# Overflow edges as full 128-row one-hot products with the other tile's half masked

### What is the reference?

```python
# layer 0
msg = relu(x[src] + edge_attr)
agg = segment_sum(msg, dst)
h = relu((x + agg) @ W1 + b1) @ W2 + b2
h = batch_norm(x + h)
# layer 1 (self loops added to the edges; norm = dis[row] * dis[col])
h = x @ W.T + b
out = relu(segment_sum(norm * h[row], col))
# layer 3 (self loops added too)
h = x @ W_conv
out = (segment_sum(norm * h[row], col) + b_conv) @ W_lin + b_lin
# around each layer
x = layernorm(x + layer(x))
```

### What was edited?

The one-hot of the overflow edges is built for both tiles of a pair at once, as two 128x128 matrices over all 128 partitions. dlB gets a column for each tile, preset to -1 in the partitions of the other tile, so that its rows in the one-hot are zero. The products then take 128 partitions of the one-hot and of the gathered rows. In layer 0, layer 1 and layer 3:

```diff
-        dlB = sb(ctx, "dlB", [P, PAIRS])
+        dlB = sb(ctx, "dlB", [P, NT])
...
+                    V.memset(dlB[:], -1.0)
...
-                        step(V.tensor_copy(dlB[to, :], B[to, 2, :, h]))
+                        step(V.tensor_copy(dlB[to, :].rearrange(two, u=2)[:, :, h], B[to, 2, :, h]))
...
+        iota_pair = iota[:].rearrange("p (o n) -> p o n", o=1).to_broadcast([P, 2, P])
+
+        def overflow_keys(k):
+
+            return dlB[:, bass.ds(k * 2, 2)].rearrange("p (u o) -> p u o", o=1).to_broadcast([P, 2, P])
+
...
-                        V.tensor_scalar(ohB[:, h, :], iota[:], dlB[:, bass.ds(q * 2 + h, 1)], None, ALU.is_equal)
+                        V.tensor_tensor(ohB[:, h, :, :], iota_pair, overflow_keys(q * 2 + h), ALU.is_equal)
...
-                        mm(o, ohB[half_, u // 2, :], pB[half_, u // 2, 0, :], start=False, stop=False)
-                        mm(o, ohB[half_, u // 2, :], pB[half_, u // 2, 1, :], start=False, stop=True
+                        mm(o, ohB[:, u // 2, u % 2, :], pB[:, u // 2, 0, :], start=False, stop=False)
+                        mm(o, ohB[:, u // 2, u % 2, :], pB[:, u // 2, 1, :], start=False, stop=True
...
-                            V.tensor_scalar(ohB[:, u // 2 % 2, :], iota[:], dlB[:, bass.ds(r * (G // 2) + u // 2, 1)],
-                                            None, ALU.is_equal).then_inc(ohB_in, 1)
+                            V.tensor_tensor(ohB[:, u // 2 % 2, :, :], iota_pair, overflow_keys(r * (G // 2) + u // 2),
+                                            ALU.is_equal).then_inc(ohB_in, 1)
...
-                        mm(psA[u % 2][:, :], ohB[half_, h % 2, :], gB[half_, h, :], start=False,
+                        mm(psA[u % 2][:, :], ohB[:, h % 2, u % 2, :], gB[:, h, :], start=False,
...
-                            V.tensor_scalar(ohB[:, u // 2, :], iota[:], dlB[:, bass.ds(r * (G // 2) + u // 2, 1)], None,
+                            V.tensor_tensor(ohB[:, u // 2, :, :], iota_pair, overflow_keys(r * (G // 2) + u // 2),
                                             ALU.is_equal)
...
-                        mm(to, gB[half_, h, :], ohB[half_, h, :], start=False, stop=True).then_inc(agg_done, 1)
+                        mm(to, gB[:, h, :], ohB[:, h, u % 2, :], start=False, stop=True).then_inc(agg_done, 1)
```

More of the change, by code:

```diff
@@ L693, in build @@
             ohA = sb(s, "ohA", [P, Q, P], F32R)
-            ohB = sb(s, "ohB", [P, 2, P], F32R)
+            ohB = sb(s, "ohB", [P, 2, 2, P], F32R)
             hs = sb(s, "hs", [P, Q, D])
@@ L990, in sums @@
                         t = Q * q + u
-                        half_ = slice((u % 2) * HALF, (u % 2 + 1) * HALF)
                         pe.wait_ge(loA, t + 1)
@@ L1269, in build @@
             ohA = sb(s, "n2_ohA", [P, Q, P])
-            ohB = sb(s, "n2_ohB", [P, 2, P])
+            ohB = sb(s, "n2_ohB", [P, 2, 2, P])
             ln = Norm(s, "n2", Q)
@@ L1402, in sums @@
                     def sums(t, u, r):
-                        h, half_ = u // 2, slice((u % 2) * HALF, (u % 2 + 1) * HALF)
+                        h = u // 2
                         pe.wait_ge(oh_in, t + 1)
@@ L1583, in build @@
             ohA = sb(s, "n4_ohA", [P, G, P])
-            ohB = sb(s, "n4_ohB", [P, G // 2, P])
+            ohB = sb(s, "n4_ohB", [P, G // 2, 2, P])
             aT = sb(s, "n4_aT", [HID, 2, P])
```

### What did one profiled run look like?

How to read it: one execution, slowest core, us unless ns; L and a number is a source line. 1 busy time by engine, 2 the same in 40 slices (tenths; PEclk the granted TensorE clock), 3 DMA queues, 4 the chain that set the end, 5 groups by cost and what they waited for, 6 DMA issues and landing times. The chain is left out here.

```text
span 1980.0 us, 32055 instructions
## 1 busy us (share of the span) xinstructions
PE 1647.6 (83%) x6701; PEld 1044.4 (53%) x6701; DVE 1484.0 (75%) x3106; ACT 714.0 (36%) x1412; POOL 1305.3 (66%) x1597
## 2 busy tenths in 40 slices
PE   4712899999999999758888886988887999968886
PEld 2311677777777676546666663222222777744443
DVE  8875677776878676378888882777787988847777
ACT  6902344444444443223343432433432333311100
POOL 4607556556565553289999994777773777777775
PEclk9855899999999999879999996999998999988889
DMA  1005335444353441155555553444442111124444
GB/s 39 0 6 170 111 109 166 123 129 148 112 162 113 144 128 65 43 170 186 180 190 182 184 180 100 145 146 145 147 140 68 50 49 50 49 82 144 143 142 137
DMA packets 152316, 236.41 MB, mean 119 GB/s; under 512 B 30371, under 2 KB 61715, under 8 KB 152272
## 3 DMA queue, kind: packets, MB, share of 16 engines
q1 hardware_dynamic: 119568, 169.01, 25.5%
q0 software_dynamic: 32704, 66.92, 12.3%
HBM read 203.24 MB, written 68.20 MB: 137 GB/s over the span
## 5 line engine op out<-in xcount | busy, mean ns | idle before, releaser
L1029 PE MATMUL psU<-w2p,gT 128*128 128x512 f32 x960 | 245.4, 406 | 22.8 <-DVE gT L882 22.6
L1019 PE MATMUL psG<-hT,w1p 128*128 128x512 f32 x960 | 245.1, 405 | 6.0 <-DVE hT L877 6.0
L818 POOL TENSOR_TENSOR S<-S,sq 128x512 f32<-128x512 f32 x80 | 106.7, 1333 | 197.3 <-ACT sq L977 194.1
L1255 PE MATMUL n_psU<-wt_parts,n_xT 128*128 128x512 f32 x960 | 233.7, 392 | 0.0
L1029 PEld LDWEIGHTS psU<-w2p,gT 128*128 128x128 f32 x960 | 176.7, 190 | 72.0 <-DVE gT L882 27.5
L1019 PEld LDWEIGHTS psG<-hT,w1p 128*128 128x128 f32 x960 | 177.8, 190 | 66.4 <-issue 26.5
L1255 PEld LDWEIGHTS n_psU<-wt_parts,n_xT 128*128 128x128 f32 x960 | 181.0, 189 | 37.4
L1072 DVE BATCH_NORM_STATS2 n_st<-n_y 128x6 f32<-128x512 f32 x240 | 165.0, 688 | 2.9
L1104 DVE TENSOR_SCALAR n_x<-n_x,n_mv,n_rs 128x512 f32<-128x512 f32 x80 | 118.4, 1480 | 56.7 <-POOL n_rs L1086 56.7
L1086 POOL TENSOR_TENSOR n_rs<-n_ve,power_of 128x1 f32<-128x1 f32 x240 | 139.8, 583 | 18.8
L1083 POOL TENSOR_TENSOR n_ve<-n_mv,power_of 128x1 f32<-128x1 f32 x240 | 84.3, 351 | 96.8 <-DVE n_mv L1078 95.8
(11 more groups left out here) (313 smaller groups left out, 3975.7 us busy)
## 6 DMA issues: line engine op xcount, KB each, us to landing
xs<-in_x SPq DMA_DIRECT2D x80, 256.0 KB, 4.2
d_dram<-ds SPq DMA_DIRECT2D x80, 256.0 KB, 3.3
X<-d_dram SPq DMA_DIRECT2D x80, 256.0 KB, 2.6
n_x<-in_x SPq DMA_DIRECT2D x80, 256.0 KB, 3.0
table<-n_h SPq DMA_DIRECT2D x80, 256.0 KB, 3.0
n_y<-table SPq DMA_DIRECT2D x80, 256.0 KB, 2.6
out_x<-n_xo SPq DMA_DIRECT2D x80, 256.0 KB, 2.1
n_rid<-rid_dram SPq DMA_DIRECT2D x80, 64.0 KB, 2.9
```

The source lines that it names most:

```text
L818: nc.gpsimd.tensor_tensor(S2[:], S2[:], sq[:, u, :], ALU.add).then_inc(s2_in, 1)
L1019: last_one = mm(psG[m % 2][:, :], w1p[:, i, c, f], hT[:, j, c, :], start=c + i + j == 0, stop=c + i == DC)
L1029: last_one = mm(psU[u % 2][:, :], gT[:, i, c, f], w2p[:, j, c, :], start=c + i + j == 0, stop=c + i == DC)
L1255: last_one = mm(psU[u % 2][:, :], xT[:, u % 2, i, f], wp[:, j, c, :], start=False, stop=c + i == DC)
```

### How long did it take before?

| what | us |
|---|---|
| median of 3 runs | 1984.35 (1979.53 to 1986.62) |
| span of the profiled execution | 1980.0 |
| TensorE busy (matmuls) | 1647.6 |
| VectorE busy | 1484.0 |
| ScalarE busy | 714.0 |
| GpSimd busy | 1305.3 |

### What happened to the run time?

The kernel now needs 0.55% more time.

| | median us (lowest to highest) | runs |
|---|---|---|
| before | 1981.38 (1975.61 to 1990.62) | 20 |
| after | 1993.4 (1985.49 to 2004.88) | 20 |

The ratio after to before is 1.0055, with a 95% interval of 1.0044 to 1.0067: the kernel became slower by about 11 us. The profiled executions have spans of 1980.0 us before and 1989.6 us after, 9.6 us apart.

The account below looks back on a forecast made before the run. The prediction took VectorE's loop, with its wait for reloaded x, to bound the first gather stage and GpSimd the other two. Sum: 1984 - 12 - 4 + 2 = 1970 us, 8 in 10 between 1952 and 1985 us.

Parts of the forecast that it names:

- 64-row products cost about 0.1 us a step: First gather stage, TensorE: steps of 0.32 to 0.34 us would become 0.23 us, 0.29 us less per tile, 23 us over 80 tiles.
- the second and third gather stages (layers 1 and 3) would gain little: There GpSimd sets the pace, so the 48 us or so that TensorE saves turn into waiting; 4 us counted.
- the wider comparison would show with 2 us: VectorE's comparison of 256 instead of 128 columns: 0.13 us more, 120 times, 16 us, nearly all under other waits; 2 us show.
- this collision: Wider two-input comparisons collide with GpSimd's gathers: 120 times 0.2 us with nothing won, ending at 2008 us; slower given 0.08.
- half of the 23 us saved in layer 0, 12 us, would lie on the path: First gather stage: faster sums shorten the loop only where VectorE waits for TensorE (14.6 us for psA); 12 us counted.

### Why was the prediction wrong?

I forecast 1970 us, 0.6% faster, and the kernel became 0.55% slower (ratio 1.0055, 1.0044 to 1.0067). The main cause is the term I thought harmless: the comparison that builds a pair's one-hots as one two-input operation of VectorE. With the 64-row products put back and this comparison kept, the kernel took 1990.69 us beside 1977.53 us for the kernel before; with the comparison split into two one-input ones and the 128-row products kept, it took 1975.8 us beside the same 1977.53 us. The comparison costs about 12 to 13 us; what the products give as they stand can't be told from nothing (ratio 0.9996, 0.9985 to 1.0008).

- **That 64-row products cost about 0.1 us a step, 0.29 us in each tile: right.** With the change the starts are 0.23 us apart all through, where they were 0.32 to 0.34 us.
- **That the second and third gather stages (layers 1 and 3) would gain little, since GpSimd sets the pace there: right in kind.** TensorE's wait ahead of its sums grew from 25.9 to 64.5 us and from 35.3 to 65.9 us. I counted 4 us; with 128-row products and one-input comparisons the two stages got 0.5 and 0.7 us shorter.
- **That the wider comparison would show with 2 us: this step failed.** I priced VectorE's time alone, 0.13 us a pair, and put it under other waits. In layer 1 GpSimd's issue of the overflow rows' gather (into n_gB) runs beside the comparison and went from 1.00 to 1.22 us, on the very engine that I had called the one without slack; the stage went from 311.5 to 317.8 us, and all its gathers' issues together from 137.3 to 143.7 us. With one-input comparisons that issue was 1.00 us again and the stage 311.0 us. Layers 0 and 3 lost too: between two kernels in which nothing but the comparisons differed, and TensorE was kept busy through its long wait, the three gather stages differed by 4.9, 6.2 and 1.6 us. I had named this collision as the way to a slower kernel, at 0.2 us in each of 120 comparisons, and gave it 0.08. The size was right for the 40 of layer 1; the chance was far too low, given that I had read GpSimd as the engine without slack there.
- **That half of the 23 us saved in layer 0, 12 us, would lie on the path: this step failed too.** With 128-row products and one-input comparisons layer 0 went from 665.3 to 663.8 us only. TensorE's wait ahead of the second dense layer grew from 22.6 to 46.5 us with the change, and after the longer wait the granted clock was often at the lower of its two levels (1.2 GHz): a group of twelve products then took 4.4 to 4.6 us in place of 3.06 us, seven times in nineteen, two before. With eight filler products in that wait no group was slow, and layer 0 took 658.9 us in place of 667.5 us, and 654.0 us in place of 663.8 us with one-input comparisons. Without the lost clock the products bring about 8 us by an estimate: 665.3 - 654.0 = 11.3 us, less 3 us for the two slow groups of the kernel before. So the 12 us was too high by a third, and then the clock took most of it back.

That VectorE and GpSimd hinder each other is in the Trainium skill, "SBUF — State Buffer", section "Who interferes with whom": a VectorE instruction with two SBUF inputs contends with a GpSimd instruction that reads SBUF, and one with a single SBUF input does not, outside its two-port modes. The traces agree on two inputs: in 136 pairs of layer 1, over four kernels, the two-input comparison started just ahead of the gather's issue, and the issue gave way in every one (1216 ns in place of 998 ns). The one-input comparisons were not free of it here. In 135 such pairs the issue gave way in 16 (1.06 to 1.08 us), and in the other 119 the comparison did (0.32 in place of 0.27 us). Whether these comparisons ran in a two-port mode no trace shows. By the same section the one that gives way blocks until the other has finished. The traces agree: an issue that gave way ends 0.87 to 0.88 us after the end of VectorE's instruction, at lengths of 0.27, 0.40 and 0.67 us.

What stays open: no run had a two-input comparison of 128 columns. By the rows above it would take 0.27 us and, if it never gave way either, stretch the issue to 1.08 us; so I estimate that of the 0.22 us about 0.08 us come from the issue being the one that gives way, and 0.14 us from the longer instruction. How the loss splits over the stages is known from the traces and not from the timed runs: with only layer 1's comparison split, the timed median stayed near the change's (1988.61 us beside 1977.53 us, ratio 1.0056), although in that trace the stage was 5.6 us shorter; with the two-input comparison in layer 1 alone the kernel was 3.4 us slower than before (ratio 1.0017, 0.9997 to 1.0038). How the comparison costs layer 0 its 4.9 us was not found. And the filler was not tried in the kernel before, so the 8 us are an estimate.

### What carries over to other kernels?

Where GpSimd sets the pace, look at what VectorE runs at the moment GpSimd issues its gathers: one broadcast comparison with two inputs can be dearer than two with one input, though it is shorter on VectorE. What such an instruction costs the issue is what is left of it when the issue is 0.13 us old, and not its own time. Time saved on TensorE ahead of a wait for another engine becomes idle time, and the idle time can cost clock behind it; count a saving there only up to the wait, and if the wait can't be shortened, try a few filler products in it.

### What did the runs show of the hardware?

- Two products over the same 64 rows start 0.34 us apart, where 128-row products of the same 512 columns start 0.23 us apart. The extra 0.1 us came with each of the two products on a part of the rows, and once more with the first full one behind them, throughout layer 0.
- GpSimd's issue of an indirect gather took 1.00 us undisturbed, 1.08, 1.22 and 1.39 us beside VectorE instructions of 0.27, 0.40 and 0.67 us, and then ended 0.87 to 0.88 us after them. Whether the issue or VectorE gave way differed: a two-input comparison that started 0.06 us ahead of the issue never did, a one-input one did in 119 of 135 pairs.
- The granted clock was at its lower level after some idles of TensorE and not after others of the same length: 3.09 us ahead of a slow group and 3.02 us ahead of a fast one in the same trace. Over all traces slow groups stood behind idles of 1.74 to 3.21 us, fast ones behind idles of up to 3.16 us. With filler products in the wait, the idle was at most 1.44 us and no group was slow.
